# Eight row tiles of layer 0 turned by VectorE and partition moves instead of TensorE

### What does this kernel compute?

```python
# layer 0
deg = adj.sum(axis=1)
dis = (deg + EPS) ** (-0.5)
a_norm = dis[:, None] * adj * dis[None, :]
x = layernorm(x + (a_norm @ x) @ W.T + b)
# layer 1 (layer 2 alike, with biases and adj added in place of multiplied)
scores = (H @ W_Q) @ (H @ W_K).T * A / sqrt(512)
x = layernorm(x + softmax(scores, axis=1) @ (H @ W_V))
# layer 3
x = layernorm(x + relu((a_norm3 @ x + x) @ W + b))
```

### Which lines change?

For tiles 5, 7, ..., 19 of layer 0 the transposes are left out and `flip`, `move`, `split_hi_of` and `split_lo_of` are used, with the scale of layer 0. The flip of tile t+2 is made in VectorE's work of tile t, its moves are issued at the end of SyncE's list of tile t. In layer 0 the adjacency loads move behind the fetches and stores of each tile. `blocks` and `columns` being in use, the x tiles for layer 1 are fetched into a ring of two slots in `qT` (before: five slots in `blocks`), and the weight halves are built in `w16` (before: in `columns`).

```diff
+FLIPPED_FIRST = tuple(range(5, TILES - 1, 2))
...
-            return X_RING // 2 if l == 1 else X_RING
+            return 2 if l == 1 else X_RING
...
+            if l == 1:
+                return qT[:, r, :, :, :].rearrange("p h k n -> p (h k n)").bitcast(F32)
...
-        unit_halves = columns_flat[:, 0:KD * D].bitcast(F16).rearrange("p (h n) -> p h n", h=2)
-        first_halves = w16[:, :, :, :].rearrange("p h k n -> p h (k n)")
+        unit_halves = w16[:, :, :, :].rearrange("p h k n -> p h (k n)")
...
 # SyncE, load
-                elif l == 0 or isinstance(t, int) and t == 2:
+                elif l == 0 and t - 2 not in FLIPPED_FIRST or isinstance(t, int) and t == 2:
                     sp.wait_ge(group_turned, groups_of(l, t - 2))
                 else:
                     sp.wait_ge(flipped, inner(l, t - 2) + 1)
 # SyncE, keep
-                sp.wait_ge(group_lo, groups_of(0, t))
+                if t in FLIPPED_FIRST:
+                    for h in range(2):
+                        sp.wait_ge(half_lo[h], inner(0, t) + 1)
+                else:
+                    sp.wait_ge(group_lo, groups_of(0, t))
 # SyncE, body
-                    if l == 0 and t < 2:
+                    if l == 0 and not last:
                         if first:
                             for pair in range(2):
                                 load(0, pair + 2, pair)
...
                         if not first:
                             store_turned(0, t - 1, 1 - s)
-                        if not is_tail(t) and not first:
+                        if t + 2 in FLIPPED_FIRST:
+                            load(0, t + 3, 1 - s)
+                            move(0, t + 2, s)
                             keep(t + 1, 1 - s)
+                        elif not is_tail(t) and not first:
+                            keep(t + 1, 1 - s)
+                            if t + 3 < TILES:
+                                load(0, t + 3, 1 - s)
 # TensorE, aggregate
-                    if is_attention[l] and not is_end(t):
+                    if is_attention[l] and not is_end(t) or l == 0 and t in FLIPPED_FIRST:
                         for h in range(2):
                             pe.wait_ge(half_lo[h], inner(l, t) + 1)
...
-                            if not is_tail(t):
+                            if not is_tail(t) and t + 1 not in FLIPPED_FIRST:
                                 turn_group(t + 1, 1 - s, g)
 # ScalarE, rows
-                    if l == 0 and not is_tail(t):
+                    if l == 0 and t + 1 in FLIPPED_FIRST:
+                        split_hi_of(t + 1, 1 - s)
+                    elif l == 0 and not is_tail(t):
                         copy_tail(t + 1, 1 - s)
 # VectorE, rows
                     for g in range(CHUNKS):
-                        if l == 0 and not is_tail(t):
+                        if l == 0 and t + 2 in FLIPPED_FIRST and g == 4:
+                            flip(0, t + 2, s)
+                        if l == 0 and t + 1 in FLIPPED_FIRST:
+                            if g in (0, 2):
+                                split_lo_of(t + 1, 1 - s, (g // 2,))
+                        elif l == 0 and not is_tail(t):
                             lo_of_group(t + 1, 1 - s, g)
                         if not first:
                             if g == 1:
                                 update(t - 1, 1 - s)
```

More of the change, by code:

```diff
@@ L283, in group_bank @@
         def group_bank(l, t, s, g):
-            return turn_bank[(nth_group(l, t, g) if l == 0 and isinstance(t, int) and t < 2 else s * CHUNKS + g) % 4]
+            return turn_bank[(nth_group(0, t, g) if l == 0 else s * CHUNKS + g) % 4]
         w_in = {i: sem(f"w_in{i}") for i in (WK1, WQ2, WK2, WV2, W0, WQ1)}
@@ L392, in graph_layers, with inner_before, turned_before @@
         INNER = TILES - 2
+        FLIPS = len(FLIPPED_FIRST)
+        def inner_before(l):
+            return FLIPS + (l - 1) * INNER
         def inner(l, t):
-            return (l - 1) * INNER + t - 1
+            return FLIPPED_FIRST.index(t) if l == 0 else inner_before(l) + t - 1
+        def turned_before(t):
+            return len([i for i in range(t) if i not in FLIPPED_FIRST])
         def ends_before(l, t):
-            return TILES * min(l, 1) + 2 * max(l - 1, 0) + (t if l == 0 else t // (TILES - 1))
+            return turned_before(t) if l == 0 else turned_before(TILES) + 2 * (l - 1) + t // (TILES - 1)
         PAIR = [(0, 0), (0, 1), (0, 2), (1, 0), (0, 3), (1, 1), (0, 4), (1, 2), (0, 5), (1, 3), (1, 4), (1, 5)]
@@ L499, in load @@
                     else:
-                        sp.wait_ge(flipped, (l - 1) * INNER)
-                elif l == 0 or isinstance(t, int) and t == 2:
+                        sp.wait_ge(flipped, inner_before(l))
+                elif l == 0 and t - 2 not in FLIPPED_FIRST or isinstance(t, int) and t == 2:
                     sp.wait_ge(group_turned, groups_of(l, t - 2))
@@ L539, in fetch_turned @@
                     for h in range(2):
-                        sp.wait_ge((moved if t < X_RING // 2 else half_lo)[h], (l - 1) * INNER * (MOVED if t < X_RING // 2 else 1))
+                        sp.wait_ge((moved if t < X_RING // 2 else half_lo)[h], inner_before(l) * (MOVED if t < X_RING // 2 else 1))
                 sp.dma_start(x_arrival_slot(l, t), xt_dram[l - 1, t]).then_inc(x_back[t % x_ring(l)], 16)
             def keep(t, s):
-                sp.wait_ge(group_lo, groups_of(0, t))
+                if t in FLIPPED_FIRST:
[3 more added lines that the diff above has]
+                    sp.wait_ge(group_lo, groups_of(0, t))
                 if not isinstance(t, int):
@@ L777, in project @@
                             if l == 1:
-                                pe.wait_ge(group_lo, CHUNKS * TILES)
+                                pe.wait_ge(group_lo, CHUNKS * ends_before(1, 0))
                             else:
@@ L878, in aggregate @@
                         if l == 0:
-                            if not is_tail(t):
+                            if not is_tail(t) and t + 1 not in FLIPPED_FIRST:
                                 turn_group(t + 1, 1 - s, g)
-                            pe.wait_ge(group_lo, CHUNKS * t + g + 1)
+                            if t not in FLIPPED_FIRST:
+                                pe.wait_ge(group_lo, nth_group(0, t, g) + 1)
                         if is_attention[l]:
@@ L977, in _ @@
                     act.wait_ge(scales_set, 1)
-                    nc.scalar.activation(first_halves[:, 0, :], slot(W0T), ACT.Copy, scale=early_scale[:, 0:1]).then_inc(split_hi, 1)
+                    nc.scalar.activation(unit_halves[:, 0, :], slot(W0T), ACT.Copy, scale=early_scale[:, 0:1]).then_inc(split_hi, 1)
                 elif o < 3:
@@ L1018, in split_hi_of @@
                         act.wait_ge(kept[1], 16 * TILES // 2)
+                    if l == 0:
+                        act.wait_ge(kept[s], per_slot(0, t, s) - 16)
                     for h in range(2):
                         act.wait_ge(moved[h], (inner(l, t) + 1) * MOVED)
-                        nc.scalar.activation(half_of_pT(s, h), columns[:, 2 * h:2 * h + 2, :, :], ACT.Copy, scale=2.0 ** P_BITS)\
+                        nc.scalar.activation(half_of_pT(s, h), columns[:, 2 * h:2 * h + 2, :, :], ACT.Copy,
+                                             scale=2.0 ** P_BITS if l else ascale[:, 0:1])\
                             .then_inc(half_hi[h], 1)
@@ L1212, in _ @@
             dve.wait_ge(split_hi, 1)
-            nc.vector.scalar_tensor_tensor(first_halves[:, 1, :], slot(W0T), early_scale[:, 0:1], first_halves[:, 0, :],
+            nc.vector.scalar_tensor_tensor(unit_halves[:, 1, :], slot(W0T), early_scale[:, 0:1], unit_halves[:, 0, :],
                                            ALU.mult, ALU.subtract).then_inc(split_lo, 1)
@@ L1270, in flip @@
                 n = inner(l, t)
-                dve.wait_ge(exps_done, (l - 1) * TILES + t + 1)
+                if l:
+                    dve.wait_ge(exps_done, (l - 1) * TILES + t + 1)
+                else:
+                    dve.wait_ge(a_in[s], a_loaded(0, t, s))
                 for h in range(2):
@@ L1334, in split_lo_of @@
                 def split_lo_of(t, s, halves_=(0, 1), l=l):
+                    factor = 2.0 ** P_BITS if l else ascale[:, 0:1]
                     for h in halves_:
@@ L1339, in split_lo_of @@
                             rows_i = slice(i * SQ, (i + 1) * SQ)
-                            nc.vector.scalar_tensor_tensor(pT[:, s, TILES:BLOCKS, rows_i], columns[:, i, 0:TILES - 1, :], 2.0 ** P_BITS,
+                            nc.vector.scalar_tensor_tensor(pT[:, s, TILES:BLOCKS, rows_i], columns[:, i, 0:TILES - 1, :], factor,
                                                            pT[:, s, 0:TILES - 1, rows_i], ALU.mult, ALU.subtract)
@@ L1343, in split_lo_of @@
                         third = pT[64:96, s, TILES - 1, both].rearrange("p (i n) -> p i n", i=2)
```

(3 more changed lines are left out.)

### What did one profiled run look like?

The page is one execution under the profiler, slowest core; times in us unless marked ns, Lnnn a source line. Parts: engine busy times, 40 slices in busy tenths (PEclk is TensorE's granted clock), DMA queues, the critical chain, the costliest instruction groups (busy, mean ns, idle before and its releaser), DMA issues.

```text
span 2314.9 us, 33774 instructions
## 1 busy us (share of the span) xinstructions
PE 2263.3 (98%) x12815; PEld 1154.1 (50%) x12815; DVE 1419.9 (61%) x2670; ACT 560.8 (24%) x743; POOL 162.5 (7%) x292
## 2 busy tenths in 40 slices
PE   7989999999999999999999999999999999999997
PEld 4545555545555555554554555555555554444443
DVE  5885666554666766677675566666666667333333
ACT  3872333221222122221233222122221224100000
POOL 0001111110000000000000000000000000011111
PEclk9999999999999999999999999999999999999999
DMA  9747877860344444433453144444433446133342
GB/s 371 286 175 266 292 263 274 295 209 1 103 125 126 125 116 125 123 111 112 120 162 106 36 130 125 126 117 124 124 109 112 119 107 197 42 138 134 134 147 93
DMA packets 121453, 347.16 MB, mean 150 GB/s; under 512 B 22078, under 2 KB 55870, under 8 KB 103202
## 3 DMA queue, kind: packets, MB, share of 16 engines
q1 hardware_dynamic: 107026, 298.03, 40.1%
q0 software_dynamic: 14336, 47.89, 6.1%
HBM read 209.67 MB, written 78.49 MB: 124 GB/s over the span
## 4 chain that ended last, share of the span: by engine, by line
PE 86%; DVE 4%; SPq 3%; issue 3%; ACT 2%; DMA 2%; POOL 0%; DVEq 0%; ACTq 0%; POOLq 0%
PE bank L898 46%; PE bank L815 23%; PE bank L786 8%; PE bank L800 5%; PE bank L836 2%; SPq L520 2%; PE bank L852 1%; ACT junk L958 1%; DMA m<-in_L_gnn_Wv 1%; DVE cmax L1400 1%; PE bank L727 1%; ACT arow L1061 0%; DMA pT<-in_adj 0%; DVE pT L1340 0%; DVE deg L1191 0%
## 5 line engine op out<-in xcount | busy, mean ns | idle before, releaser
L898 PE MATMUL bank<-v,pT 128*128 128x512 f16 x5248 | 1163.3, 380 | 5.7 <-DMA pT<-turned_adjacency 2.7
L898 PEld LDWEIGHTS bank<-v,pT 128*128 128x128 f16 x5248 | 512.2, 98 | 592.8 <-issue 12.6
L815 PE MATMUL bank<-xT,qT 128*128 128x512 f16 (+1 forms) x3168 | 617.4, 354 | 0.5 <-DVE qT L1377 0.5
L815 PEld LDWEIGHTS bank<-xT,qT 128*128 128x128 f16 x3168 | 293.3, 98 | 312.2 <-DVE qT L1377 1.0
L1021 ACT ACTIVATE pT<-columns 128x1408 f16<-128x1408 f32 x80 | 110.2, 1377 | 561.2 <-DMA columns<-blocks 561.2
L786 PE MATMUL bank<-w,xT 128*128 128x512 f16 x1056 | 231.7, 379 | 2.5 <-ACT v L1004 1.7
L1061 ACT ACTIVATE arow<-arow,negmax,const 128x2708 f32<-128x2708 f32 x44 | 116.3, 2643 | 371.9 <-DVE negmax L1418 196.7
L1275 DVE STREAM_TRANSPOSE blocks<-arow 128x2688 f32<-128x2688 f32 x40 | 119.1, 2978 | 120.2 <-ACT arow L1061 120.2
L786 PEld LDWEIGHTS bank<-w,xT 128*128 128x128 f16 x1056 | 102.3, 98 | 128.3 <-issue 8.3
L1400 DVE TENSOR_REDUCE cmax<-arow 128x1 f32<-128x512 f32 (+1 forms) x264 | 158.9, 615 | 2.5
L1353 DVE SCALAR_TENSOR_TENSOR pT<-bank,ascale,pT 128x512 f16<-128x512 f32 x132 | 87.9, 679 | 96.2 <-ACT pT L1043 95.6
(11 more groups left out here) (188 smaller groups left out, 1325.0 us busy)
## 6 DMA issues: line engine op xcount, KB each, us to landing
arow<-in_adj SPq DMA_DIRECT2D x67, 1354.0 KB, 6.4
columns<-blocks SPq DMA_DIRECT2D x640, 88.0 KB, 2.1
turned_adjacency<-pT SPq DMA_DIRECT2D x22, 1376.0 KB, 6.2
pT<-turned_adjacency SPq DMA_DIRECT2D x22, 1376.0 KB, 5.8
x_rows<-xn POOLq DMA_DIRECT2D x66, 256.0 KB, 2.4
x_turned<-xt SPq DMA_DIRECT2D x264, 64.0 KB, 4.6
xr<-x_rows POOLq DMA_DIRECT2D x66, 256.0 KB, 3.1
blocks<-x_turned SPq DMA_DIRECT2D x46, 256.0 KB, 6.4
```

The costliest lines, as they stand in the source:

```text
L815: last = nc.tensor.matmul(b[:, 0:w], qT[:, s, qh, k, :], xT[:, xh, k, 512 * c:512 * c + w], start=(n == 0), stop=(n == 3 * KD - 1))
L898: last = nc.tensor.matmul(out_bank[s][:, :], pT[:, s, ph * TILES + k, :], v16[:, k, vh, :], start=(k == 0 and ph + vh == 0), stop=(k == TI ...
```

### How fast was the old version?

| what | value |
|---|---|
| time, median of 3 (lowest, highest) | 2317.12 us (2312.85, 2317.84) |
| profiled execution: its time, its span | 2316.43 us, 2314.9 us |
| TensorE (PE) busy | 2263.3 us, 98% |
| VectorE, ScalarE busy | 1419.9 us, 560.8 us |
| PE's share of the chain that ended last | 86% |
| moves `columns<-blocks`, issue to landing | median 2.1 us |
| layer 0, row tiles begin on PE at | 364.6, 380.8, 397.0 us |
| window 364 to 396 us: PE, VectorE, ScalarE busy | 32.0, 19.96, 9.06 us |
| the same window: DMA share, rate | 0.82, 291 GB/s |
| attention layer, window 764 to 796 us: DMA share | 0.43 |

### Faster or slower?

Slower: a run takes 3.1% more time than it did.

| what | before | after |
|---|---|---|
| time, median of 6 (lowest, highest) | 2316.02 us (2312.85, 2317.84) | 2386.93 us (2381.63, 2389.96) |
| ratio, 95% interval | | 1.0307 (1.0294 to 1.032) |
| profiled span | 2314.9 us | 2384.1 us |
| short last row tile of layer 0 begins on PE | 494.4 us | 563.0 us |

What follows compares the result with a forecast made beforehand. The prediction took TensorE, without idle time mid-layer 0, as the bound: 4.2 us waiting less 2.4 saved loses 1.8 a flipped tile, 14 us over eight, plus 5 added, giving 2336 us, range 2311 to 2356.

Steps and rivals of the forecast that it cites:

- The saving, 19 us: TensorE in layer 0: 22 transposes cost 2.4 us a row tile; eight tiles losing them take off 19 us at most.
- The chain, slower than what it replaces: Flip to finished split at layer 0's flipped tiles: TensorE waits 4.2 us against 2.4 saved, 1.8 lost; slower 0.77.
- The start of the moves: SyncE in layer 0: stores from 381.2 take 1.8 us, load 0.5, then moves; the row tile ahead begins at 380.8.
- The end of the split: Layer 0: 16 moves to 393.5, landing 395.5, ScalarE's copy 1.4 us, VectorE's subtractions 1.9: 398.8; TensorE free at 394.6.
- Five us added: Layer 0: 5 us more for later loads, moves' bytes on DMA 0.82 busy, and flips late where GpSimd's reduction delays normalisation.
- The ring of two slots: Layer 1 refills its x slots through two slots, with 49 us of projection ahead: nothing counted.
- The way to a faster kernel: Moves issue and land earlier, the wait stays near 1.2 us, eight tiles give back 10 us: 2307 us; faster 0.17.

### Why the direction was right and the size far too small

The main cause: turning a row tile by flip, moves and split is a chain that ends 21.9 us after the start of the row tile ahead of it (read at tile 9, the third of the eight), and TensorE has only 14.0 us of work in that time. It waits 6.5 to 12.3 us at each of the eight flipped tiles, 72.6 us in all, and runs on at the low clock behind each wait, 16.4 us; 19.2 us of transposes saved are set against it. Sum 69.8, measured 70.9 us by the medians and 69.2 by the spans; as the kernel before had 4.2 us of waiting and low clock of its own early in layer 0 that the changed one has not, the match to 1 us is partly luck. With the list of flipped tiles empty and all other edits kept the kernel took 2314.87 us against 2314.21 before: the side edits cost nothing.

- *The saving, 19 us.* Right: 176 transposes of 0.109 us are gone.
- *The chain, slower than what it replaces.* Right in kind: flip, stores, load, 16 moves one after another, copies, subtractions. The chance of 0.77 for slower was on the right side.
- *The start of the moves, 2.7 us after the row tile ahead begins.* Too early. Measured 3.9 at tile 9: four stores took 2.25 us rather than 1.8, and the flip of the normalised rows ended later than assumed.
- *The end of the split: the last move's landing, then 1.4 us of copy and 1.9 us of subtraction, 15.3 us after the first move.* This is the step that failed. Measured 17.9. The end is set by the first half: it lands 9.8 us after the first issue, since the moves share the DMA engines with a 1.35 MB load just ahead (share 0.92; with the moves ahead of the load 7.5 us), and 8.2 us follow, as ScalarE copies it (1.5 us) and VectorE does the first half (2.0), a row tile's update of 2.6 us, and only then the second half (2.0). The prediction took the second half's landing and read VectorE as free. Together with the start this makes a wait of 8.1 us where 4.2 were forecast, and the sum had only 4.2 less 2.4 saved, 1.8 us a tile. With the moves ahead of stores and load the second half's landing did set the end, 16.0 us after the first move, so the forecast chain is near the truth only for moves with nothing ahead of them.
- *Five us added for late loads and the late normalisation, over all eight tiles.* Too little. Tiles 7 and 13 of the eight, where VectorE waits 5.4 and 5.1 us for GpSimd's rstd ahead of the flip, lose 11.8 each; tile 5, whose flip waits 2.1 us for its load and starts 0.9 us after the row tile ahead of it, where tile 9's starts 3.5 us before, loses 12.3.
- *The clock.* Left out altogether. The granted clock was 1.00 up to 320 us, two microseconds into the wait, and 0.50 by its end, and 16 matmul instructions took 5.32 us in place of 3.03. This cost 16.4 us, nearly all that the removed transposes gave (19.2). The Trainium skill, TensorE: Matmul & The Clock Gate, "What's actually happening", says that the throttled state is the default and activity releases it; the trace agrees, 0.50 in the idle stretch from 322 to 326 us.
- *The ring of two slots, counted as nothing.* Right, by the kernel without flips.

The range ended at 2356 us, and neither the wait's doubling nor the clock was in it. The way to a faster kernel that the prediction named, moves that come earlier, was tried. With the moves ahead of stores and load the split came in time or at most 1.6 us late at five of the eight tiles and 6.8 to 8.7 us late at the other three, but TensorE waited 65.1 us for the next adjacency rows, which came later still: 2377.8 us. With that load also on ScalarE's queue the two ran at once at five of the eight tiles, the moves slower for it, at the other three the moves began late, and 45.7 us of waiting stayed: 2361.3 us. Carrying only 6 of 22 blocks in each move, which no longer computes layer 0, took 12 us off: 2374.6 us. Doing both subtractions before the row tile's update made TensorE wait for the update instead: 2390.3 us. Issuing half the moves from ScalarE made it 2400.2 us. So none of the links that were changed carries the loss alone: inside one row tile the DMA engines have to bring 1.4 MB of moves and 1.35 MB of adjacency rows, and issues, order and VectorE's program order add to that. How the loss divides among them is not shown. On queues the Trainium skill, DMA: Bandwidth & Descriptors, "Issuing engines are not separate DMA queues", says that DMAs started by different engines run on the same 16 DMA engines and interleave; the runs agree: with the load on a queue of its own and issued 0.5 us behind the first move, the first half of the moves landed 12.4 us after its first issue, with the load behind all of them 7.5.

What stays open: whether a flip placed two row tiles ahead, with a third slot for the adjacency rows, would pay, and whether the load on its own queue would do better a few microseconds ahead of the moves at every tile: at the three tiles where it was 4.3 to 9.2 us ahead, the first half landed in 6.6 to 7.8 us. No run here tried either.

### What carries over to other kernels?

Work taken off a saturated engine pays only if its substitute ends inside the time that the engine now has until it needs the result: add up that chain for one tile, from the last free input to the last consumer, with every instruction that stands between its steps in each engine's program order, before multiplying the saving by the tiles. Take landing times from a stretch with the DMA share that the new place has, not from the page's median: the median of 2.1 us at 0.43 busy became 4.0 us (2.1 to 6.5) behind a load at 0.92. And each new wait of several microseconds on TensorE costs more than its length, here 2.0 us extra per wait, because the clock falls.

### What did the runs show of the hardware?

- Sixteen moves of 88 KB took SyncE 10.2 to 11.4 us to issue in layer 0 of the changed kernel and 10.0 in layer 1; beside a load on another queue, at a DMA share of 0.97, it was 11.8. A busy DMA slows the issue little, it slows the landing.
- First issue to landing of eight such moves: 6.6 to 7.5 us with nothing ahead in the queue, 9.1 to 10.8 right behind a 1.35 MB load, 10.7 to 12.4 with that load started within 0.8 us of them from another queue, and 6.6 to 7.8 with it started there 4.3 to 9.2 us earlier. For the moves a load beside them was worse than one ahead of them.
- TensorE's granted clock after 6.5 to 12.3 us of idling was at the lower level, and the surcharge until the next group was 1.5 to 2.8 us each time, with no clear tie to the length of the wait: 1.5 us behind 12.3 and 2.8 behind 7.7. Behind the wait of 2.5 us in the kernel before it was 1.7.
